# Layer norm spread over three engines, first task loads ahead of a store, and part of the planning moved

**Trace summary.** How to read it: one execution, slowest core, us unless ns; L and a number is a source line. 1 busy time by engine, 2 the same in 40 slices (tenths; PEclk the granted TensorE clock), 3 DMA queues, 4 the chain that set the end, 5 groups by cost and what they waited for, 6 DMA issues and landing times.

```text
span 376.2 us, 8170 instructions
## 1 busy us (share of the span) xinstructions
PE 336.7 (90%) x2085; PEld 280.5 (75%) x2086; DVE 247.3 (66%) x792; ACT 181.0 (48%) x526; POOL 226.1 (60%) x208
## 2 busy tenths in 40 slices
PE   0577999798989999957999999999999999999990
PEld 0574586345666777756999999999999999999880
DVE  3758996899669889851788865555555555555450
ACT  1650167667013334332688855555555555555450
POOL 1690445566575777890366666666666666666564
PEclk9998999999999999996999999999999999999997
DMA  8996123524156646614798767666666667776544
GB/s 243 352 292 172 43 72 110 177 92 154 58 166 205 192 151 202 213 56 112 192 307 195 113 111 114 102 110 111 110 107 111 110 110 112 112 112 107 63 46 52
DMA packets 50096, 52.36 MB, mean 139 GB/s; under 512 B 5632, under 2 KB 47120, under 8 KB 50072
## 3 DMA queue, kind: packets, MB, share of 16 engines
q0 software_dynamic: 14640, 19.34, 30.8%
q1 hardware_dynamic: 35432, 32.73, 30.5%
HBM read 30.14 MB, written 21.91 MB: 138 GB/s over the span
## 4 chain that ended last, share of the span: by engine, by line
PE 76%; DVE 12%; DMA 3%; POOL 3%; issue 2%; SPq 1%; ACT 1%; DVEq 1%; POOLq 1%; another core or an unknown queue 0%; ACTq 0%
PE bank L1448 64%; PE bank L1794 5%; PE bank L1818 4%; POOL x_all L697 3%; PE bank L1545 2%; DVE lneg L1235 1%; DMA x_all<-in_L_attn_x 1%; DVE lex L1245 1%; DMA out_rows<-y,idx 1%; DVE logit_left L1085 1%; PE bank L1696 1%; DVE stats L1020 1%; SPq L649 1%; DVE top L1076 1%; DVEq L1348 1%
## 5 line engine op out<-in xcount | busy, mean ns | idle before, releaser
L782 POOL DMA_INDIRECT out_rows<-y,idx x79 | 122.9, 1556 | 81.2 <-ACT y L993 62.4
L749 POOL DMA_INDIRECT xn_by_expert<-x_all,slot_i x64 | 64.8, 1012 | 41.5 <-DMA xn_by_expert<-x_all,slot_i 21.2
L1426 DVE SCALAR_TENSOR_TENSOR act<-bank,xg,sg 128x224 f32<-128x224 f32 x79 | 35.5, 450 | 46.6 <-ACT sg L980 45.9
L1448 PE MATMUL bank<-wgu_hi,xh 128*128 x158 | 65.3, 413 | 0.0
L1448 PE MATMUL bank<-wgu_lo,xh 128*128 x158 | 58.5, 370 | 0.0
L1448 PE MATMUL bank<-wgu_hi,xl 128*128 x158 | 58.2, 369 | 0.0
L1418 DVE TENSOR_TENSOR xl<-bank,xh 128x256 fp32r<-128x256 f32 x79 | 33.5, 424 | 32.4 <-ACT xh L973 29.7
L980 ACT ACTIVATE sg<-bank 128x224 f32<-128x224 f32 x79 | 28.3, 358 | 53.9 <-PE bank L1448 52.2
L1448 PE MATMUL bank<-wdn_hi,ah 112*128 x158 | 51.3, 324 | 0.8 <-issue 0.7
L1448 PE MATMUL bank<-wdn_hi,al 112*128 x158 | 44.5, 282 | 0.0
L1448 PE MATMUL bank<-wdn_lo,ah 112*128 x158 | 44.4, 281 | 0.0
(11 more groups left out here) (239 smaller groups left out, 647.9 us busy)
## 6 DMA issues: line engine op xcount, KB each, us to landing
xg<-xn_by_expert SPq DMA_DIRECT2D x79, 129.0 KB
wgu<-in_L_ffn_gate_proj SPq DMA_DIRECT2D x16, 224.0 KB, 7.2
wgu<-in_L_ffn_up_proj SPq DMA_DIRECT2D x16, 224.0 KB, 7.6
wdn<-in_L_ffn_down_proj SPq DMA_DIRECT2D x16, 224.0 KB, 7.9
x_all<-in_L_attn_x SPq DMA_DIRECT2D x8, 256.0 KB, 5.0
xr<-in_L_attn_x SPq DMA_DIRECT2D x14, 128.0 KB
out_rows<-xr SPq DMA_DIRECT2D x14, 128.0 KB
out_rows<-y,idx POOLq DMA_INDIRECT x79
```

What stands on the lines that cost most here:

```text
L749: gp.indirect_dma_start(xs_d, bass.IndirectOffsetOnAxis(slot_i[:, z, r:r + 1], 0), x_all[:, z, :], None).then_inc(xs_in[p], DMA)
L782: gp.indirect_dma_start(out_rows, bass.IndirectOffsetOnAxis(idx[r % RING][:, 0:1], 0), ysb[r % 4][:, :], None, compute_op=ALU.add).then_in ...
L1426: nc.vector.scalar_tensor_tensor(av[t.par][:, :], bank[2 + t.par][:, I:2 * I], xg[t.slot][:, D + 1:D + 2], sg[t.par][:, :], ALU.mult, ALU. ...
L1448: return nc.tensor.matmul(o, lhsT, rhs, start=start, stop=stop)
```

**Old kernel.**

| what | before |
|---|---|
| median of 3 executions | 377.5 us (376.29 to 380.14) |
| the profiled execution | 378.28 us, its span 376.2 us |
| PE busy | 336.7 us (90%) |
| DVE busy | 247.3 us (66%) |
| POOL busy | 226.1 us (60%) |
| ACT busy | 181.0 us (48%) |
| POOL's 8 normalisations (line 697) | 9.7 us, 1,216 ns each |
| ACT's 8 normalisations (line 808) | 4.3 us, 592 ns each |
| PE's idle time ahead of the tasks' first turns (line 1794) | 6.2 us, ended by the DMA that fills `xg` |
| chain that ended last | PE 76%, DVE 12%, DMA 3%, POOL 3% of the span |

**Computes.**

```python
xn = layernorm(x)                                  # no weights
# attention: content part and rotated position part, keys averaged in blocks of 64
k2, v2 = pool(k), pool(v)                          # 14 block means and the last 128 keys
scores = (q_sem @ k_sem2 + q_geo @ k_geo2) / sqrt(32) * exp(logit_scale)
attn = softmax(where(k_pos <= pos, scores, -1e9)) @ v2 @ Wo
# experts
p = softmax(xn @ router_w.T + expert_bias)
top_w, top_idx = top_k(p, 4); top_w /= top_w.sum()
ffn = sum(top_w[k] * down[e_k](silu(xn @ gate[e_k]) * (xn @ up[e_k])) for k in 4)
out = x + attn + ffn
```

**Modification.** Five things. Of POOL's eight normalisations, the last four go to DVE (tiles 12 and 13, right after the second half's statistics) and ACT (tiles 14 and 15, between its copies of turned tiles); `below_b`, which POOL makes after its share, is now waited for by PE before the ranking and no longer by DVE before the logits. SP reads the numbers of the first four tasks earlier, and issues these four loads before it stores the attention's sum of the sixth pair, not after. `plan_tasks` is cut in two, and its first half runs in unit 0. The two `diagonals` go from unit 0 to units 3 and 6. `weights(2)` goes from unit 3 to 5, and `weights(3)` from 6 to 7.

```diff
--- before.py
+++ after.py
@@ -379,6 +379,8 @@
         SPLITS = ((), (4,), (5,), (6,), (7,), (8,), ())
         SENT = 11
         LOW_AT, OVERLAP = 11, 8
+        BY_POOL, BY_VECTOR = range(GT, 2 * GT), range(3 * GT, 3 * GT + 2)
+        BY_SCALAR = [z for z in range(NT) if z not in BY_POOL and z not in BY_VECTOR]
         IN_LOOP = 9
         HIGH_FROM, LOW_FROM = 1, 2
         L_BANKS = ((1, 2), (3, 5))
@@ -642,8 +644,7 @@
                 elif i >= 2:
                     load_between(i + 7, i + 11)
                 load_residual(i + 2)
-            for i in range(REMOTE - 3, REMOTE - 1):
-                store_sum(i)
+            store_sum(REMOTE - 3)
 
             def tile_of(j):
                 return sp.value_load(td_i[0:1, ds(j, 1)], min_val=0, max_val=N * K // P - 1)
@@ -652,14 +653,15 @@
                 tile = tile_of(j) if tile is None else tile
                 sp.dma_start(xg[s][:, :], xs_d[ds(tile * P, P), :]).then_inc(xg_in[s], DMA)
 
+            tiles = [tile_of(j) for j in range(RING // 2)]
             for u in range(NB):
                 sp.wait_ge(c_rope[u], REMOTE)
                 sp.wait_ge(c_s[u], REMOTE)
-            tiles = [tile_of(j) for j in range(RING // 2)]
             for p in range(GT):
                 sp.wait_ge(xs_in[p], K * GROUPS * DMA)
             for j in range(RING // 2):
                 load_task(j, j, tiles[j])
+            store_sum(REMOTE - 2)
             for j in range(RING // 2, RING):
                 load_task(j, j)
             store_sum(REMOTE - 1)
@@ -699,9 +701,6 @@
 
             gp.wait_ge(norm_ready, 1)
             for z in range(GT, 2 * GT):
-                normalise(z)
-            gp.wait_ge(norm_ready, 2)
-            for z in range(3 * GT, 4 * GT):
                 normalise(z)
             gp.wait_ge(const_in, 2 * DMA)
             nc.gpsimd.tensor_copy(below_b[:, :], below).then_inc(sentinels_ready, 1)
@@ -823,7 +822,10 @@
             keep_turned(3)
             for z in (half + 2, half + 3):
                 normalise(z)
-            for t in range(4, TB):
+            keep_turned(4)
+            for z in (NT - 2, NT - 1):
+                normalise(z)
+            for t in range(5, TB):
                 keep_turned(t)
             act.wait_ge(xT_ready, TB)
             for b in range(NB):
@@ -1049,6 +1051,10 @@
             statistics(3)
             variance(1)
             inverse(1)
+            for z in range(3 * GT, 3 * GT + 2):
+                nc.vector.tensor_scalar(x_all[:, z, 0:D], x_all[:, z, 0:D], mean[:, z:z + 1], rstd[:, z:z + 1],
+                                        ALU.subtract, ALU.mult).then_inc(norm_ready, 1)
+
             def rope_k(t):
                 dve.wait_ge(k_raw, t + 1)
                 if t >= 4:
@@ -1064,7 +1070,7 @@
 
             dve.wait_ge(ident_in, DMA)
             dve.wait_ge(const_in, 2 * DMA)
-            dve.wait_ge(sentinels_ready, 5)
+            dve.wait_ge(sentinels_ready, 4)
             over_experts = lambda v: v.rearrange("p (t o) -> p t o", o=1).to_broadcast([P, NT, E])
             over_tiles = lambda v: v.rearrange("p (o e) -> p o e", o=1).to_broadcast([P, NT, E])
             for t in range(TB):
@@ -1161,7 +1167,7 @@
 
             iota_p = const(ca, CA, "iota_p")
 
-            def plan_tasks():
+            def count_tasks():
 
                 link(nc.vector.tensor_scalar(b_i[:, :], last_e, 0.0, None, ALU.add))
                 nc.vector.tensor_scalar(c_i[:, :], ends_e, float(P - 1), None, ALU.add)
@@ -1171,6 +1177,9 @@
                 link(nc.vector.tensor_copy(tiles_f[:, :], c_i[:, :]))
                 link(nc.vector.tensor_tensor(tasks[:, :], tiles_f[:, :], bound[:, 1, :], ALU.subtract))
                 link(nc.vector.tensor_scalar(tasks[:, :], tasks[:, :], 1.0, None, ALU.max))
+
+            def plan_tasks():
+
                 link(nc.vector.tensor_tensor_scan(task_end[:, :], ones[:, 0:E], tasks[:, :], 0.0, ALU.mult, ALU.add))
                 link(nc.vector.tensor_tensor(bound[:, 0, :], task_end[:, :], tasks[:, :], ALU.subtract))
                 link(nc.vector.tensor_scalar(begun[:, :], bound[:, 0, :], iota_p, None, ALU.is_le))
@@ -1291,23 +1300,24 @@
 
                 if n == 0:
                     build_values()
-                    dve.wait_ge(rep_kept, REP_ON_ACT)
-                    dve.wait_ge(rep_spread, 2 * HKV - REP_ON_ACT)
-                    diagonals(bd_s, rep_s, bds_ready)
-                    diagonals(bd_g, rep_g, bdg_ready)
+                    count_tasks()
                 elif n == SPREAD_AT - 2:
                     plan_tasks()
                 elif n == SPREAD_AT - 1:
                     bound_tasks()
                 elif n == SPREAD_AT:
-                    weights(2)
+                    dve.wait_ge(rep_kept, REP_ON_ACT)
+                    diagonals(bd_s, rep_s, bds_ready)
                 elif n == SPREAD_AT + 1:
                     keep_tables()
+                elif n == 5:
+                    weights(2)
                 elif n == 6:
-                    weights(3)
-                elif n == 5:
+                    dve.wait_ge(rep_spread, 2 * HKV - REP_ON_ACT)
+                    diagonals(bd_g, rep_g, bdg_ready)
                     split_low(0)
                 elif n == 7:
+                    weights(3)
                     split_low(1)
 
             l_largest(0)
@@ -1455,7 +1465,12 @@
                     pe.wait_ge(xT_ready, t - 1)
                 for b in range(NB):
                     z = NB * t + b
-                    pe.wait_ge(xn_pool if z // GT % 2 else xn_scalar, z // (2 * GT) * GT + z % GT + 1)
+                    if z in BY_POOL:
+                        pe.wait_ge(xn_pool, BY_POOL.index(z) + 1)
+                    elif z in BY_VECTOR:
+                        pe.wait_ge(norm_ready, 2 + BY_VECTOR.index(z) + 1)
+                    else:
+                        pe.wait_ge(xn_scalar, BY_SCALAR.index(z) + 1)
                     for c in range(DC):
                         last = nc.tensor.transpose(bank[TURN_BANKS[t % 2]][:, (b * DC + c) * P:(b * DC + c + 1) * P], x_all[:, z, c * P:(c + 1) * P], ident)
                 last.then_inc(xn_turned, 1)
@@ -1493,6 +1508,7 @@
             block_means(0)
             block_means(1)
             pe.wait_ge(chosen_ready, 1)
+            pe.wait_ge(sentinels_ready, 5)
             mm(bank[RANK_BANK][:, 0:(NT + 1) * E], below_b[:, :], chosen[:, :], True, False)
             for s in range(1, NT + 1):
                 last = mm(bank[RANK_BANK][:, s * E:(NT + 1) * E], ones_b[:, :], chosen[:, 0:(NT + 1 - s) * E], False, s == NT)
```

**Predicted.** The prediction took PE to bound the tasks and DVE to pace the last queries' units up to 5. Gains of 4.1, 1.5, 4.5 and 1.5 us summed to 11.6 us, giving 366.0 us, range 361.5 to 371.0.

**Outcome.** Faster: a run takes 3.0% less time than it did.

| | before | after |
|---|---|---|
| median time | 378.73 us (376.29 to 380.14) | 366.78 us (365.75 to 368.53) |
| ratio of after to before, 95% interval | | 0.9696 (0.9626 to 0.9766) |
| the profiled execution, its span | 378.28 us, 376.2 us | 365.75 us, 363.9 us |
| PE's idle time ahead of the tasks' first turns | 6.2 us | 3.1 us |
| POOL's normalisations | 8 in 9.7 us | 4 in 5.0 us |

The account below looks back on a forecast made before the run.

Parts of the forecast that it names:

- The earlier choice of experts: First stage: DVE starts picking near 17.7 us and `chosen` ends about 29.0 instead of 33.15, 4.1 us earlier.
- PE's projections would then set the pace to the end: First stage: projections, one every 1.42 us, pace DVE; the eighth ends near 27.4, or 27.7 with ACT's extra normalisations.
- DVE's lighter units: Units of the last queries: some 2.3 us of DVE's work leaves units 0 to 5; 1.5 us taken as gain.
- The switch: Start of the tasks: first rows land near 166 us instead of 171.53, 5.5 us earlier, 4.5 counted.
- from the scores on: Switch to the tasks: first loads issue once the last scores end (163.64 us), landing near 166 after 2.06 us.
- The clock: First tasks: PE's clock, 0.60 from 172 to 178 us after idle time, mostly stays up, 1.5 us more.
- the last two terms: Switch and start of the tasks: 4.5 us from earlier first loads and 1.5 us from PE's clock staying up.

**Why the prediction was right in its sum, and which terms were off.**

The prediction said 366.0 us, a fall of 11.6 us, in four terms: 4.1 us from an earlier choice of experts, 1.5 us from DVE's lighter units, 4.5 us at the switch to the tasks, and 1.5 us of PE's clock behind it. The kernel took 366.78 us, ratio 0.9696 (0.9626 to 0.9766). So the sum is right, with a mechanism that holds in the first stage and in the units, and with a step at the switch that failed. The main causes of the gain are two orders, each shown by a run of its own: SP's loads of the first task rows no longer stand behind a store (with that alone the kernel was 1.8% faster, ratio 0.9823, 0.9752 to 0.9894), and DVE no longer waits for `below_b` at the end of POOL's row (with that wait alone moved 1.1%, ratio 0.9894, 0.9823 to 0.9965; with the normalisations spread as well 1.7%, ratio 0.9827, 0.9777 to 0.9878). Moving DVE's work between the units alone gave 0.5% (0.9950, 0.9921 to 0.9979). The three separate parts add up to 4.0%, the whole gives 3.0%; the intervals are too wide to call the difference a loss between them.

- **The earlier choice of experts, 4.1 us.** Mechanism right: before, DVE stood idle for 5.71 us until POOL's `below_b` and began the picking at 22.69 us; after, it began at 17.63 us, as predicted (17.7). Counted from the start of the last step of the second half's statistics, `chosen` starts 11.43 us later after and 15.90 before, 4.5 us less. In time the term was too small: with the wait moved and the normalisations spread, and nothing else, the kernel took 372.15 us beside 378.16, about 6.5 us less (4.6 to 8.4). Where the rest arises no row settles. Wrong was that PE's projections would then set the pace to the end: the eighth was done at 26.68 us, not near 27.7, since the last three follow each other without turns between them, and DVE waited for PE only 0.3 us in all. DVE's own rounds set the end. The prediction also didn't separate the wait from the spread: the wait alone brings DVE's start forward by the full 5 us while POOL still does eight tiles. The spread's share comes from elsewhere, and its cause is only argued. With the wait alone, two DVE subtractions took 0.68 and 0.74 us beside POOL's copies, and the other six 0.18 to 0.39; after, two beside the same copies took 0.35 and 0.31. The Trainium skill's page "GPSIMD Engine Reference", Specifications, says that POOL's SBUF interfaces are shared with DVE, with contention where a DVE instruction has two SBUF inputs; these subtractions have two, and these rows agree, though in the kernel with four of POOL's splits moved back one took 0.19 us beside such a copy.
- **DVE's lighter units, 1.5 us.** Right: with DVE's `diagonals` and `weights` put into later units and the planning cut in two, and nothing else, the kernel took 1.9 us less, within 0.8 to 3.0.
- **The switch, 4.5 us.** Too large for this kernel. The step that failed is that the loads would go out "from the scores on" and that only DVE's softmax would then be in the way. They went out at 158.01 us, 2.6 us behind the end of the scores (155.41), because the rows they read were still being scattered by POOL: SP waited for the last scatter, which landed at 157.76. The gap between the scores and the first turn of task rows fell by 3.2 us, from 8.02 to 4.84. The prediction had no term for the scatters, and the profile before gave no hint of them: there the last one was issued 6.00 us ahead of the end of the scores. In each of the seven other executions it was only 0.28 to 2.52 us ahead, with a landing some 2.6 us after the issue, also in three kernels in which neither the first stage nor POOL's work ahead of the tasks was edited. The row of 64 scatters took 115.3 us from first to last issue before, and 117.7 to 120.7 in the others; POOL's waits in it for earlier scatters to land were 21.2 us before, 25.8 after and 22.8 to 31.1 in the rest. So the scatters weren't brought into the way by the earlier first stage; the profile before was the exception. That they held the first tasks of the kernel after is shown by its chain of waits. What would free them stays open: with four of POOL's splits of weights put behind them the gap was 2.95 us, but the row of scatters was no shorter (119.8 us), the scores came 3.9 us later, and the kernel's ratio to before was 0.9720, beside 0.9696 for the change itself.
- **The clock, 1.5 us.** Too large as well: from the first turn to the end it is 203.65 us after and 204.54 before, 0.9 us. The clock behind the gap goes with the gap, though not among the long ones. Every gap had 1.8 us of PE's work in it. After the five of 8.0 to 9.1 us (before, and in the four runs in which the store still went first) the next 6 us had a mean granted clock of 0.54 to 0.67; after the 4.84 us of the kernel after, 0.75; after 3.14 us (SP's order alone) and 2.95 us (POOL's splits behind its scatters), 1.00. A stretch between 0.5 and 1.00 held both levels, 1.2 and 2.4 GHz. The Trainium skill's page "TensorE: Matmul & The Clock Gate", What's actually happening, has an idle PE fall to the lower level and a busy one return to the higher; these rows agree. But the price was set too high even for a clock that stays up: with 1.00 behind the gap the stretch from the first turn to the end took 203.45 us (SP's order alone) and 203.82 (splits behind the scatters), 1.1 and 0.7 us less than before, within 0.2 us of the 203.65 after with its 0.75.

Together the last two terms are 4.1 us (212.56 to 208.49 from the scores to the end) where 6.0 were predicted. With SP's order alone they are 6.0, the predicted sum, and with the splits late 5.8. That the total came out all the same is luck: the first stage's two edits gave more time by themselves than predicted, the switch less, and the two misses nearly cancel. The profiles agree so well with the sum for one more such reason: the profile before held 1.35 us between `chosen` and the first row maxima (26.79 us at a clock of 0.94, 25.44 at 1.00 after) that no other run of the same code had.

**What to carry to other kernels.**

Look at what the last item of a serial list is before moving the list's work: one semaphore that five items count up makes the first use wait for the slowest, and moving that one wait gave 3.5 us by the medians, where splitting the work added 2.5 (with intervals that overlap). Where one engine issues DMAs in a fixed order, ask of each issue what it waits for, and put those whose operands come last behind those that the next stage starts with; moving cheap reads forward is worth nothing while they stay behind such an issue. When a gap closes, look for what else had been hidden in it: here it was a row of scatters, which one profile showed well ahead of need and seven others didn't. So look at more than one execution before a wait is taken for settled.

**What the runs showed of the hardware.**

- The same DVE code stalls in some executions and not in others: waits put down to "remote" of 0.67 us (before), 1.27 us (with SP's order alone changed), 1.21 and 1.29 us (with POOL's splits put behind its scatters) ahead of the units' copies, and 2.56 us ahead of a row maximum in after, of which the scores that it needs explain 0.8. What it is, no row shows. Two profiles that differ by under 3 us at some point can't be compared there without a third.
- SP's reads of a number from SBUF are slow one after the other: the four reads took 2.7 us before (166.43 to 169.12), and 2.45 us with the reads moved ahead of waits that were over.
- A 128x256 normalisation with two per-row operands took 1,216 ns on POOL, 592 on ACT, and 406 to 486 on DVE.
- The same 64 scatters of POOL, with waits for their own landings between them, took 115.3 to 120.7 us from first to last issue in the profiles of eight kernels, and the last was issued 0.28 to 6.00 us ahead of the end of the last scores.
